# Filling a block-diagonal operand by copies within SBUF, and storing the results as one row, in a recommendation tower

## The chip, the cores and the metric

The kernel runs on one core of a Trainium2 chip. The metric is the time of one execution on the device, in microseconds; the kernel before has a median of 191.39 us over 3 runs (190.89 to 191.43).

## The reference, cut to what matters

For each of 512 samples, 50 embedding rows of 16 numbers are looked up, one per table; all pairs of them are multiplied (a Gram matrix, upper triangle), and the 1225 products go with 16 dense numbers through a small tower to one number per sample.

```python
e = stack([tbl_f[ids[:, f]] for f in range(50)], axis=1)       # 512 x 50 x 16
gram = einsum('bid,bjd->bij', e, e)[:, I_IDX, J_IDX]           # 512 x 1225
x = concatenate([gram, dense_ctx], axis=1)                     # 512 x 1241
h = relu(x @ W_top1 + b_top1)                                  # 512 x 512
h = relu(h @ W_top2 + b_top2)                                  # 512 x 256
out = h @ W_top3                                               # 512 x 1
```

## The kernel before, in words

**Two ways to the embeddings.** The 27 largest tables are gathered from HBM by 112 indirect DMAs issued by GpSimd (POOL): 14 blocks of 8 (`gathered[0]` to `gathered[13]`), 128 rows of 64 bytes each, into `emb`. The other 23 tables are short; their rows are picked in the first 45 us by one-hot matmuls (lines 303 and 590).

**Steps.** The 512 samples go in 16 steps of 32. In step k TensorE turns the gathered block that the step needs (`turn_step`, line 331, tile `tr`), ScalarE lays it out in `xt` (`place_left` and `lay_out`, lines 503 to 516; line 510 is what raises `xt_ready`), and then `bd` is made: for 8 sample groups o, the rows of `xt` that belong to group o stay, all others become zero. VectorE makes the first 5 or 6 groups with one multiplication by a mask (`spread`, line 633), ScalarE the others with 2 or 3 (line 521). `multiply(k)` (lines 410 and 412, 16 matmuls in the page's count) gives the Gram products in PSUM, and ScalarE and VectorE copy them to `z` (lines 558, 563, 698, 700). `bd` has two buffers (NBD = 2), so that of step k waits for the multiplication of step k-2.

**Order on TensorE.** Each engine runs its queue in order. The tables `middle` and `after` put the tower's parts before and after `multiply(k)`: `top1` (first layer, over 13 slices of `z`, in 6 chunks of samples), `turn` (transposes of `h1`), `top2` (second layer). For the steps in `EARLY` (1 to 7, and 12) the block is turned and laid out one step ahead; steps 8, 9, 10, 11, 13, 14 and 15 are turned just before their own `middle` part. Block 7 serves step 8, block 8 step 9, block 9 step 10, block 10 steps 11 and 12, block 11 step 13, block 12 step 14, block 13 step 15. The transpose of a block stands in TensorE's queue behind all that the step before left there.

**End.** `last(i)` on VectorE (lines 666 and 671) leaves the results of sample group i as a column of `y`. SP stores each of the 5 columns as soon as it is there (line 283): 64 or 128 partitions, 4 bytes each.

```python
            for i, chunks in enumerate(GROUPED):
                sp.wait_ge(y_ready, i + 1)
                at, n = CHUNKS[chunks[0]][0] * PER_STEP, samples(*chunks)
                sp.dma_start(out[at:at + n, :], y[0:n, i:i + 1]).then_inc(stored, 16)
```

Of the kernel before, what the change touches and what calls it, by code (L numbers as in the profile page):

```python
# [24 lines left out]
P = 128  # L25
FIELDS, DIM, BATCH = 50, 16, 512
# [100 lines left out]
def build(nc, table, idx, picked_ids, tabs_in, const_in, rest_in, zrow_in, corner_in, w1_in, w2_in, b2_in,  # L127
# [4 lines left out]
    with ExitStack() as ctx:  # L132
        def sb(name, shape, dt=fp32):
            return ctx.enter_context(nc.sbuf_tensor(name, shape, dt))
# [4 lines left out]
        def sem(name):  # L139
            return ctx.enter_context(nc.semaphore(name))  # L140
# [27 lines left out]
        h2w = sb("h2w", [P, H2])  # L168
        ones = sb("ones", [1, P])
        y = sb("y", [P, len(GROUPED)])  # L170

        tabs = w1[:, :, :].rearrange("p k n -> p (k n)")[:, 0:TABS * P].rearrange("p (g x) -> p g x", x=P)

# [44 lines left out]
        gathered = [sem(f"gathered{j}") for j in range(BLOCKS)]  # L218
        turned, flat_ready, xt_ready = sem("turned"), sem("flat_ready"), sem("xt_ready")
        bd_low, bd_high, h1_added = sem("bd_low"), sem("bd_high"), sem("h1_added")  # L220
        gram_ready, z_d, z_c, z_a, z_b = [sem(n) for n in ("gram_ready", "z_d", "z_c", "z_a", "z_b")]
        h1_ready, h1_copied, h1_turned, h1t_ready = sem("h1_ready"), sem("h1_copied"), sem("h1_turned"), sem("h1t_ready")
        h2_ready, h2_biased, y_ready, stored = sem("h2_ready"), sem("h2_biased"), sem("y_ready"), sem("stored")
        ones_ready = sem("ones_ready")
        block = ctx.enter_context(nc.Block())

        def samples(*chunks):
            return sum(len(CHUNKS[c]) for c in chunks) * PER_STEP
# [21 lines left out]
        @block.sync  # L250
        def _(sp):
            sp.dma_start(ids[:, :, :], idx).then_inc(ids_here, 16)

            sp.wait_ge(qh_ready, 1)
            sp.dma_start(scratch.rearrange("a (p x) -> p a x", p=P), qh8[:, :, :]).then_inc(scratch_ready, 16)
            sp.wait_ge(scratch_ready, 16)
            fields = scratch.rearrange("a (f b) -> a f b", b=BATCH)
            for i, f in enumerate(BATCHES):
                f = slice(f[0], f[-1] + 1)
                sp.dma_start(qh[:, :, f, :], fields[:, f, :].partition_broadcast(P)).then_inc(qh_here[i], 16)  # L260
                if i < 2:
                    sp.dma_start(tabs[:, TAB_PARTS[i + 1], :], tabs_in[:, TAB_PARTS[i + 1], :]).then_inc(tabs_here[i + 1], 16)
                if i == 0:
                    for j in range(P // QUAD):
                        own = fields[0, SHORTS + j:PICKED:4, :]
                        sp.dma_start(qb[QUAD * j:QUAD * (j + 1), 0:own.shape[0], :],
                                     own.partition_broadcast(QUAD)).then_inc(qb_here, 16)

            sp.wait_ge(lo_ready, 3)
            for i, part in enumerate(PIECES):  # L270
                sp.dma_start(w1[:, part, :], w1_in[:, part, :]).then_inc(w1_here[i], 16)
            sp.dma_start(w2[:, :, :], w2_in).then_inc(w2_here, 16)
            sp.dma_start(b2[:, :], b2_in.partition_broadcast(P)).then_inc(w2_here, 16)
            sp.dma_start(w3[:, :], w3_in.partition_broadcast(P)).then_inc(w2_here, 16)

            sp.wait_ge(masked_ready, PICKED)
            sp.dma_start(z[SPARE:P, :, :], rest_in).then_inc(rest_here, 16)
            sp.dma_start(z[NL:NL + 1, :, :], zrow_in).then_inc(rest_here, 16)
            sp.dma_start(z[39:NL, 11:13, :], corner_in).then_inc(rest_here, 16)
            for i, chunks in enumerate(GROUPED):  # L280
                sp.wait_ge(y_ready, i + 1)
                at, n = CHUNKS[chunks[0]][0] * PER_STEP, samples(*chunks)
                sp.dma_start(out[at:at + n, :], y[0:n, i:i + 1]).then_inc(stored, 16)
            sp.wait_ge(stored, 16 * len(GROUPED))

        @block.tensor
        def _(pe):
# [92 lines left out]
            def top2(i, start=0, stop=MS):  # L380

                n = samples(*GROUPED[i])
                if start == 0:
                    if i == 0:
                        pe.wait_ge(w2_here, 48)
                    elif i < len(GROUPED) - 1:
                        pe.wait_ge(h2_biased, i)
                    pe.wait_ge(h1t_ready, GROUPED[i][-1] + 1)
                for m in range(start, stop):
                    mm = nc.tensor.matmul(h2_of[i][0:n, 0:H2], h1t[:, i % 2, m, 0:n], w2[:, m, :],  # L390
                                          start=m == 0 and i < len(GROUPED) - 1, stop=m == MS - 1)
                if stop == MS:
                    mm.then_inc(h2_ready, 1)

            def start_with_bias():

# [4 lines left out]
                nc.tensor.matmul(h2_of[-1][0:n, :], ones[:, 0:n], b2[0:1, :], start=True, stop=False)  # L401

            def multiply(k):
                pe.wait_ge(bd_low, k + 1)
                pe.wait_ge(bd_high, k + 1)
                if k >= 2:
                    pe.wait_ge(z_a, k - 1)
                    pe.wait_ge(z_b, k - 1)
                for b in range(STEP):
                    nc.tensor.matmul(gram[0:NL, k % 2, b, 0:GROUPS * WL], xt[:, k, b, 0:NL],  # L410
                                     bd[:, k % NBD, :, b, FIELDS - WL:FIELDS], start=True, stop=True)
                    mm = nc.tensor.matmul(gram[RCOL:RCOL + NR, k % 2, b, 0:GROUPS * WR], xt[:, k, b, RCOL:RCOL + NR],  # L412
                                          bd[:, k % NBD, :, b, 0:WR], start=True, stop=True)
                mm.then_inc(gram_ready, 1)

            pe.wait_ge(const_here, 16)
            for g in range(PICKED):
                pick_rows(g)
                if g % PER == 1 and g > PER:
# [5 lines left out]
                      13: [(top1, 2, 12), (turn, 2)], 14: [(top1, 3, 4, 8)], 15: [(start_with_bias,), (turn, 3), (top1, 4, 0, 4)]}  # L425
            after = {2: [(top1, 0, 0, 4)], 3: [(top1, 0, 4, 8)], 4: [(top1, 0, 8)], 5: [(turn, 0)],
                     6: [(top1, 1, 0, 4)], 7: [(top2, 0)], 8: [(top1, 1, 7, 10)],
                     9: [(top1, 1, 12), (turn, 1)],
                     10: [(top2, 1), (top1, 2, 3, 5)], 11: [(top1, 2, 8, 9)], 12: [(top1, 2, 9, 12)],
                     13: [(top2, 2), (top1, 3, 0, 4)], 14: [(top1, 3, 8)],  # L430
                     15: [(top1, 4, 4), (top1, 5, 0, 4), (turn, 4), (top1, 5, 4), (top2, 3, 0, 1), (turn, 5),
                          (top2, 3, 1), (top2, 4)]}
            for k in range(STEPS):
                if k and k not in EARLY:
                    turn_step(k)
# [9 lines left out]
        def _(act):  # L445
# [67 lines left out]
            def lay_out(k, src):  # L513

                nc.scalar.copy(xt[:, k, :, RCOL:RCOL + GATHERED - 13], src[:, :, 13:])
                nc.scalar.copy(xt[:, k, :, RCOL + 37:RCOL + 37 + GATHERED - 26], src[:, :, 26:])
                if k >= NBD:
                    act.wait_ge(gram_ready, k - NBD + 1)
                act.wait_ge(xt_ready, k + 1)
                for o in range(lower(k), GROUPS):  # L520
                    cp = nc.scalar.mul(bd[:, k % NBD, o, :, :], xt[:, k, :, COLS:COLS + FIELDS],  # L521
                                       const[:, C_MASK + o:C_MASK + o + 1])
                cp.then_inc(bd_high, 1)
# [43 lines left out]
        @block.vector  # L567
        def _(dve):
            nc.vector.memset(ones[:, :], 1.0).then_inc(ones_ready, 1)
            dve.wait_ge(ids_here, 16)  # L570
            nc.vector.tensor_tensor(rows[:, :], ids[:, 0, :], ids[:, 1, :], ALU.add).then_inc(rows_ready, 1)

# [2 lines left out]
            nc.vector.tensor_scalar(qh32[:, 1, :], pid[:, :], LOW - 1, None, ALU.bitwise_and).then_inc(split, 1)  # L575
            dve.wait_ge(split, 2)
            nc.vector.tensor_copy(qh8[:, :, :], qh32[:, :, :]).then_inc(qh_ready, 1)
            def rest_of_tables(i):
                dve.wait_ge(hi_ready, i + 1)
                nc.vector.tensor_tensor(lo[:, TAB_PARTS[i], :], tabs[:, TAB_PARTS[i], :],  # L580
                                        hi[:, TAB_PARTS[i], :].bitcast(fp32), ALU.subtract).then_inc(lo_ready, 1)
# [42 lines left out]

            def spread(k):

                dve.wait_ge(xt_ready, k + 1)
                if k >= NBD:
                    dve.wait_ge(gram_ready, k - NBD + 1)
                shape = [P, lower(k), STEP, FIELDS]  # L630
                cols = xt[:, k, :, COLS:COLS + FIELDS].unsqueeze(1).to_broadcast(shape)
                own = const[:, C_MASK:C_MASK + lower(k)].unsqueeze(2).unsqueeze(3).to_broadcast(shape)
# [24 lines left out]
            def last(i):  # L657
# [11 lines left out]
                else:  # L669
                    biased = h2_of[i][0:n, :]  # L670
                nc.vector.scalar_tensor_tensor(out=h2w[0:n, :], in0=biased, scalar=0.0, in1=w3[0:n, :],  # L671
                                               op0=ALU.max, op1=ALU.mult, accum_out=y[0:n, i:i + 1]).then_inc(y_ready, 1)

            def split_z(c):
                if c > SPLIT[0]:
                    dve.wait_ge(h1_ready, c)
                at = CHUNKS[c][0] * PER_STEP
                for i in range(len(PIECES)):
# [4 lines left out]
            middle = {10: [(relu_h1, 1)], 13: [(relu_h1, 2)], 14: [(last, 2)], 15: [(relu_h1, 3)]}  # L683
            after = {3: [(split_w1, 0)], 4: [(split_w1, 1)], 5: [(relu_h1, 0), (split_w1, 2)],
                     6: [(split_w1, 3, 4)], 7: [(last, 0), (split_w1, 5, 6)], 8: [(split_w1, 7, 8, 9)],
                     9: [(split_z, 2), (split_w1, 10, 11, 12)], 10: [(last, 1)], 12: [(copy_h1, 2)],
                     13: [(split_z, 3)], 14: [(copy_h1, 3)],
                     15: [(relu_h1, 4), (relu_h1, 5), (last, 3), (last, 4)]}
            spread(0)
            for k in range(STEPS):  # L690
                if k and k not in EARLY:
# [72 lines left out]
```

## Time and profile before

| what | value |
|---|---|
| median of 3 runs | 191.39 us (190.89 to 191.43) |
| span of the profiled execution (the only time given for it) | 196.0 us |
| TensorE matmuls busy | 130.6 us (67%), 668 instructions |
| VectorE busy | 100.1 us (51%), 143 instructions |
| ScalarE busy | 87.4 us (45%), 202 instructions |
| GpSimd busy | 124.4 us (63%), 116 instructions |
| mean granted TensorE clock | 0.843 |

The share of the span says how long an engine had an instruction under way, not that the end waited for it. "Idle before, and what ended it" is printed behind an instruction in the timeline. A granted clock of 1.00 is 2.4 GHz, one of 0.50 is 1.2 GHz.

### The profile page before, as it was taken

Reading aid. Unit: us, or ns where it says so; the run is one execution under the profiler, and the core shown is the slowest. Engines: PE = TensorE matmul, PEld = TensorE weight load, DVE = VectorE, ACT = ScalarE, POOL = GpSimd, SP = SyncE. Lnnn points to the kernel's source line nnn. Section 1 sums busy time; section 2 is a strip of 40 time slices with the busy share of each in tenths; the row PEclk is TensorE's granted clock in tenths of the full one; section 3 lists DMA queues with packets and bytes.
Section 4 is the critical chain, followed back from the end, with each engine's and each line's share of the span. In section 5 each row is a group of like instructions: output and inputs, shape, how many; then the busy total and the mean of one; then the engine's idle time right before and its main releaser. Section 6 shows DMA issues by size and latency. Waiting matters only on the chain.

```text
span 196.0 us, 2024 instructions
## 1 busy us (share of the span) xinstructions
PE 130.6 (67%) x668; PEld 79.2 (40%) x668; DVE 100.1 (51%) x143; ACT 87.4 (45%) x202; POOL 124.4 (63%) x116
## 2 busy tenths in 40 slices
PE   0055999984982809459892776922997797299910
PEld 0032366553641507344540244712675675043500
DVE  1249998955681705946564239510465644035300
ACT  2225574348782607846480656301475643114100
POOL 2877887788887778788787878777877770000000
PEclk9998599996699796957999588885599999759985
DMA  6599799312001000000011000025000001000000
GB/s 159 117 345 369 240 376 397 99 8 49 5 3 10 5 7 5 5 7 5 7 8 6 5 7 7 7 6 7 10 7 5 7 5 2 0 3 0 0 0 0
DMA packets 7797, 11.32 MB, mean 58 GB/s; under 512 B 3120, under 2 KB 5840, under 8 KB 7528
## 3 DMA queue, kind: packets, MB, share of 16 engines
q1 hardware_dynamic: 3772, 9.54, 13.7%
q0 software_dynamic: 3584, 0.92, 8.0%
q10 hardware_dynamic: 432, 0.74, 1.4%
q8 instruction: 5, 0.08, 0.2%
q14 instruction: 4, 0.03, 0.0%
HBM read 11.17 MB, written 0.03 MB: 57 GB/s over the span
## 4 chain that ended last, share of the span: by engine, by line
POOL 62%; issue 17%; PE 8%; DMA 6%; POOLq 1%; DVE 0%; ACT 0%; DVEq 0%
POOL emb L246 62%; DMA emb<-in_table,rows 5%; PE h1p L358 2%; PE gram L358 1%; PE h1tp L377 1%; DMA ids<-in_idx 1%; PE gram L390 1%; PE gram L410 1%; PE h2p L390 1%; POOLq L132 1%; PE gram L401 1%; ACT h L529 0%; PE gram L412 0%; PE tr L331 0%; DVE h2w L671 0%
## 5 line engine op out<-in xcount | busy, mean ns | idle before, releaser
L246 POOL DMA_INDIRECT emb<-in_table,rows x112 | 124.2, 1109 | 36.8 <-issue 33.8
L633 DVE TENSOR_TENSOR bd<-xt,const 128x1000 f32<-128x1000 f32 (+1 forms) x16 | 20.9, 1304 | 39.2 <-ACT xt L510 36.5
L410 PE MATMUL gram<-bd,xt 128*63 128x192 f32 x128 | 32.7, 413 | 3.7 <-ACT bd L521 2.6
L412 PE MATMUL gram<-bd,xt 128*61 128x208 f32 x128 | 34.6, 427 | 0.0
L331 PE MATMUL tr<-const,emb 128*128 128x128 f32 x14 | 5.3, 379 | 33.9 <-DMA emb<-in_table,rows 33.9
L410 PEld LDWEIGHTS gram<-bd,xt 128*63 128x63 f32 x128 | 20.7, 173 | 14.2 <-issue 6.3
L358 PE MATMUL h1p<-w,z 128*128 128x512 f32 (+2 forms) x74 | 25.0, 694 | 0.1
L558 ACT COPY z<-gram 29x416 f32<-29x416 f32 x16 | 14.0, 874 | 24.8 <-PE gram L412 24.7
L698 DVE COPY z<-gram 31x352 f32<-31x352 f32 x16 | 12.2, 761 | 22.2 <-PE gram L412 22.1
L303 PE MATMUL gram<-onehot,hi 128*128 128x512 f32 x23 | 12.0, 521 | 14.9 <-DVE onehot L615 13.3
L412 PEld LDWEIGHTS gram<-bd,xt 128*61 128x61 f32 x128 | 20.3, 170 | 0.1
L503 ACT COPY flat<-tr 128x128 f32<-128x128 f32 x13 | 3.5, 269 | 35.1 <-PE tr L331 35.1
L590 DVE SCALAR_TENSOR_TENSOR masked<-z,const,gram 128x512 f32<-128x512 uint8 x23 | 16.9, 740 | 2.9 <-PE gram L303 2.9
L331 PEld LDWEIGHTS tr<-const,emb 128*128 128x128 f32 x14 | 2.2, 158 | 39.8 <-DMA emb<-in_table,rows 38.2
L521 ACT ACTIVATE bd<-xt,const 128x200 f32<-128x200 f32 x40 | 15.8, 451 | 0.0
L700 DVE COPY z<-gram 37x416 f32<-37x416 f32 x16 | 14.1, 884 | 2.1 <-ACT z L558 0.3
L563 ACT COPY z<-gram 39x416 f32<-39x416 f32 x16 | 14.0, 873 | 1.2 <-DVE z L698 0.8
L303 PEld LDWEIGHTS gram<-onehot,hi 128*128 128x128 f32 x23 | 5.2, 224 | 21.6 <-issue 14.7
L366 PE MATMUL h1p<-w_hi,z_lo 128*128 128x512 f32 x26 | 12.2, 469 | 1.1 <-DVE z_lo L680 1.1
L358 PEld LDWEIGHTS h1p<-w,z 128*128 128x128 f32 (+2 forms) x74 | 9.1, 171 | 8.3 <-issue 7.7
L368 PE MATMUL h1p<-w_hi,z_hi 128*128 128x512 f32 x26 | 11.4, 438 | 0.0
L367 PE MATMUL h1p<-w_lo,z_hi 128*128 128x512 f32 x26 | 11.4, 437 | 0.0
(71 smaller groups left out, 175.7 us busy)
## 6 DMA issues: line engine op xcount, KB each, us to landing
z<-scratch SPq DMA_DIRECT2D x3, 768.0 KB, 7.6
emb<-in_table,rows POOLq DMA_INDIRECT x112, 2.5
w<-in_w SPq DMA_DIRECT2D x1, 1536.0 KB, 10.0
w<-in_w SPq DMA_DIRECT2D x1, 1280.0 KB, 6.7
w<-in_w SPq DMA_DIRECT2D x2, 512.0 KB, 3.7
w<-in_tabs SPq DMA_DIRECT2D x1, 896.0 KB, 7.6
w<-in_tabs SPq DMA_DIRECT2D x1, 832.0 KB, 9.3
z<-scratch SPq DMA_DIRECT2D x1, 640.0 KB
```

Of the source, the lines that this page charges most:

```text
L246: pool.indirect_dma_start(out=emb[:, k, o * DIM:(o + 1) * DIM], out_offset=None, in_=table[:, :], in_offset=bass.IndirectOffsetOnAxis(ap=r ...
L303: mm = nc.tensor.matmul(pick[:, g % 4, :], part[:, at, :], moving, start=i == 0, stop=i == len(terms) - 1)
L358: mm = nc.tensor.matmul(h1_of[c][n * w:n * (w + 1), :], z[:, k, at:at + n], w1[:, k, :], start=k < ways, stop=k + ways >= K1 - spare)
L366: nc.tensor.matmul(h1p[:, :], z_lo[:, k, :], w1_hi[:, k, :], start=k == 0, stop=False)
L410: nc.tensor.matmul(gram[0:NL, k % 2, b, 0:GROUPS * WL], xt[:, k, b, 0:NL], bd[:, k % NBD, :, b, FIELDS - WL:FIELDS], start=True, stop=True)
L412: mm = nc.tensor.matmul(gram[RCOL:RCOL + NR, k % 2, b, 0:GROUPS * WR], xt[:, k, b, RCOL:RCOL + NR], bd[:, k % NBD, :, b, 0:WR], start=True ...
L521: cp = nc.scalar.mul(bd[:, k % NBD, o, :, :], xt[:, k, :, COLS:COLS + FIELDS], const[:, C_MASK + o:C_MASK + o + 1])
L558: nc.scalar.copy(z_at(96, RCOL + NR - 96, k, COLS), gram_at(96, RCOL + NR - 96, k, WR, COLS, COLS)).then_inc(z_c, 1)
L563: nc.scalar.copy(z_at(0, 39, k, COLS), gram_at(0, 39, k, WL, 11, COLS)).then_inc(z_a, 1)
L590: nc.vector.scalar_tensor_tensor(out=masked[:, g % NMK, :], in0=qh[:, 1, g, :], scalar=const[:, C_H:C_H + 1], in1=pick[:, g % 4, :], op0=A ...
L633: nc.vector.tensor_tensor(bd[:, k % NBD, 0:lower(k)], cols, own, ALU.mult).then_inc(bd_low, 1)
L700: nc.vector.tensor_copy(z_at(RCOL, 37, k, COLS), gram_at(RCOL, 37, k, WR, 0, COLS)).then_inc(z_b, 1)
```

## The change

`bd` is zeroed once by two memsets on VectorE. In steps 0 to 14 only the blocks on the diagonal are then written, each by its own DMA from `xt` in SBUF to `bd` in SBUF: 8 per step, 16 partitions x 4 x 50 numbers, all from SP. TensorE waits for the 8 of its step. Step 15 makes `bd` as before. The results are turned on TensorE (`turn_y`, a column of `y` to a row of PSUM), copied on VectorE into a row of SBUF (`lay_y`; the row lies in `emb`), and stored by one DMA of 512 numbers. Since `turn_y` writes beside the second layer's result in the same PSUM tile, `top2` gets a wait for `row_ready`.

```diff
+        yrow = emb[0:1, 0:BATCH // P, :].rearrange("p k x -> p (k x)")
...
-            for i, chunks in enumerate(GROUPED):
-                sp.wait_ge(y_ready, i + 1)
-                at, n = CHUNKS[chunks[0]][0] * PER_STEP, samples(*chunks)
-                sp.dma_start(out[at:at + n, :], y[0:n, i:i + 1]).then_inc(stored, 16)
-            sp.wait_ge(stored, 16 * len(GROUPED))
+            sp.wait_ge(bd_clear, NBD)
+            sp.wait_ge(small_ready, len(BATCHES))
+            for k in range(STEPS - 1):
+                sp.wait_ge(xt_ready, k + 1)
+                if k >= NBD:
+                    sp.wait_ge(gram_ready, k - NBD + 1)
+                for o in range(GROUPS):
+                    own = slice(o * DIM, (o + 1) * DIM)
+                    sp.dma_start(bd[own, k % NBD, o, :, :], xt[own, k, :, COLS:COLS + FIELDS]).then_inc(bd_here[k % NBD], 16)
+            sp.wait_ge(row_ready, len(GROUPED) - 1)
+            sp.dma_start(out.rearrange("b one -> one b"), yrow[:, :]).then_inc(stored, 16)
+            sp.wait_ge(stored, 16)
...
                     elif i < len(GROUPED) - 1:
                         pe.wait_ge(h2_biased, i)
+                        pe.wait_ge(row_ready, i)
...
+            def turn_y(i):
+
+                pe.wait_ge(y_ready, i + 1)
+                n = samples(*GROUPED[i])
+                nc.tensor.matmul(turned_at(i), y[0:n, i:i + 1], const[0:n, C_ID:C_ID + n],
+                                 start=True, stop=True).then_inc(y_turned, 1)
...
             def multiply(k):
-                pe.wait_ge(bd_low, k + 1)
-                pe.wait_ge(bd_high, k + 1)
+                pe.wait_ge(right_ready, k + 1)
+                if k < STEPS - 1:
+                    pe.wait_ge(bd_here[k % NBD], 16 * GROUPS * (k // NBD + 1))
+                else:
+                    pe.wait_ge(bd_low, 1)
+                    pe.wait_ge(bd_high, 1)
...
             nc.vector.memset(ones[:, :], 1.0).then_inc(ones_ready, 1)
+            nc.vector.memset(bd[:, 0], 0.0).then_inc(bd_clear, 1)
...
+            nc.vector.memset(bd[:, 1], 0.0).then_inc(bd_clear, 1)
...
             def spread(k):
+                if k < STEPS - 1:
+                    return
...
+            def lay_y(*groups):
+
+                dve.wait_ge(y_turned, groups[-1] + 1)
+                n = sum(samples(*GROUPED[i]) for i in groups)
+                at = CHUNKS[GROUPED[groups[0]][0]][0] * PER_STEP
+                nc.vector.tensor_copy(yrow[:, at:at + n], h2p[0:1, 256:256 + n]).then_inc(row_ready, 1)
```

`lay_out` on ScalarE returns in the same way before its masked copies, but for step 15. In the tables of TensorE `turn_y(0)` stands after step 9, `turn_y(1)` after 12, `turn_y(2)` after 14, `turn_y(3)` and `turn_y(4)` at the end; in those of VectorE `lay_y(0)` after step 10 ahead of `last(1)`, `lay_y(1)` after 12, `lay_y(2)` after 14, `lay_y(3, 4)` at the end.

SP's queue from the late loads on, before (`z<-in_...` are the loads that `z` gets after the picking):

```order
L277 DMA z<-in_rest 3x6656
L278 DMA z<-in_zrow 1x6656
L279 DMA z<-in_corner 24x1024
L283 DMA out<-y 64x1
L283 DMA out<-y 128x1 x3
L283 DMA out<-y 64x1
```

And with the change:

```order
L287 DMA z<-in_rest 3x6656
L288 DMA z<-in_zrow 1x6656
L289 DMA z<-in_corner 24x1024
L298 DMA bd<-xt 16x4x50 x120
L300 DMA out<-emb 1x512
```

The five small stores are gone; 120 copies, 8 for each of 15 steps, come in one queue, and the only store stands behind them.

TensorE's queue at step 10 before, from the last of its Gram matmuls to `top2(1)` (`h2p<-w,h1t`), with the semaphores waited for:

```order
L412 MATMUL gram<-bd,xt 61x208
L390 MATMUL h2p<-w,h1t 128x256 [waits h1t_ready,h2_biased]
L390 MATMUL h2p<-w,h1t 128x256 x3
L366 MATMUL h1p<-w_hi,z_lo 128x512
```

And with the change:

```order
L441 MATMUL gram<-bd,xt 61x208
L408 MATMUL h2p<-w,h1t 128x256 [waits h1t_ready,row_ready,h2_biased]
L408 MATMUL h2p<-w,h1t 128x256 x3
L383 MATMUL h1p<-w_hi,z_lo 128x512
```

`top2(1)` now also waits for `row_ready`, which VectorE raises with `lay_y(0)`, behind its two copies of the Gram products of step 10; what is queued behind it on TensorE is the rest of `top1(2)` and the transpose of block 10.

## Rows read from the trace of the kernel before

**Rows 1.** The page: span, busy time by engine, and the chain that ended last
```profile
span 196.0 us, 2024 instructions
...
PE 130.6 (67%) x668; PEld 79.2 (40%) x668; DVE 100.1 (51%) x143; ACT 87.4 (45%) x202; POOL 124.4 (63%) x116
...
POOL 62%; issue 17%; PE 8%; DMA 6%; POOLq 1%; DVE 0%; ACT 0%; DVEq 0%
```

**Rows 2.** Timeline, GpSimd: start us, us, engine line op out<-in [idle before <-releaser]
```profile
73.69 0.94 POOL L246 DMA_INDIRECT emb<-in_table,rows  x1 [0.30 <-issue]
74.93 2.17 POOL L246 DMA_INDIRECT emb<-in_table,rows  x1 [0.30 <-issue]
...
160.57 0.94 POOL L246 DMA_INDIRECT emb<-in_table,rows  x1 [0.30 <-issue]
```

**Rows 3.** Timeline, VectorE: a spread, and where copies of Gram products begin
```profile
74.87 1.41 DVE L633 TENSOR_TENSOR bd<-xt,const 128x1200 f32<-128x1200 f32 x1 [6.53 <-ACT xt L510]
...
101.66 0.75 DVE L698 COPY z<-gram 31x352 f32<-31x352 f32 x1 [1.72 <-PE gram L412]
...
161.79 0.78 DVE L698 COPY z<-gram 31x352 f32<-31x352 f32 x1 [1.43 <-PE gram L412]
...
187.40 0.07 DVE L671 DVE_READ_ACCUMULATOR h2w<-gram,w 64x1 f32 x1
```

**Rows 4.** Groups by line: time from issue to landing, gathers, then stores of y
```profile
DMA to landing us min/median/max: 2.2/2.5/9.7
...
DMA to landing us min/median/max: 6.0/7.2/9.1
```

**Rows 5.** Timeline, TensorE: transposes of gathered blocks
```profile
73.61 0.47 PE L331 MATMUL tr<-const,emb 128*128 128x128 f32 x1 [5.77 <-DMA emb<-in_table,rows]
97.03 0.33 PE L331 MATMUL tr<-const,emb 128*128 128x128 f32 x1 [0.51 <-DMA emb<-in_table,rows]
108.82 0.47 PE L331 MATMUL tr<-const,emb 128*128 128x128 f32 x1 [4.43 <-DMA emb<-in_table,rows]
135.77 0.47 PE L331 MATMUL tr<-const,emb 128*128 128x128 f32 x1 [7.01 <-DMA emb<-in_table,rows]
170.28 0.48 PE L331 MATMUL tr<-const,emb 128*128 128x128 f32 x1 [4.90 <-DMA emb<-in_table,rows]
```

**Rows 6.** Windows: PE, PEld, DVE, ACT, POOL busy, PEclk, DMA share, GB/s
```profile
86.00:89.00 3.00, 3.00 (x17) 2.16 (x16) 1.41 (x1) 2.67 (x9) 2.70 (x2) 0.50 0.07 6
108.80:113.80 5.00, 4.98 (x13) 2.25 (x15) 1.20 (x1) 3.54 (x11) 3.87 (x4) 0.50 0.05 5
143.10:144.80 1.70, 1.70 (x18) 1.29 (x17) 0.93 (x2) 1.04 (x2) 1.21 (x2) 1.00 0.07 5
176.70:187.00 10.30, 10.22 (x81) 4.57 (x80) 4.42 (x9) 3.00 (x4) 0.00 (x0) 1.00 0.00 0
```

**Rows 7.** Timeline, ScalarE: the copy that raises xt_ready in step 5
```profile
74.61 0.23 ACT L510 COPY xt<-flat 128x52 f32<-128x52 f32 x1
```

**Rows 8.** Timeline, SP's own queue
```profile
128.31 0.38 SPq L283 DMA_DIRECT2D out<-y  x1
...
186.10 1.88 SPq L283 DMA_DIRECT2D out<-y  x2
```

**Rows 9.** Groups by line: issues on SP, ns min/median/max, then landings of three
```profile
L279 SPq DMA_DIRECT2D z<-in_corner x1: 298/298/298, 43.7 to 43.7; - x1
L266 SPq DMA_DIRECT2D qb<-scratch x4: 432/464/828, 7.6 to 9.4; - x4
...
ids<-in_idx SPq DMA_DIRECT2D x1, 112.0 KB, 2.1
...
pid<-in_picked_ids ACTq DMA_DIRECT2D x1, 46.0 KB, 2.3
...
scratch<-qh SPq DMA_DIRECT2D x1, 23.0 KB, 2.9
```

**Rows 10.** DMA queues: packets, MB, share of 16 engines
```profile
q0 software_dynamic: 3584, 0.92, 8.0%
```

More of the change, by code:

```diff
@@ L220, in build @@
         bd_low, bd_high, h1_added = sem("bd_low"), sem("bd_high"), sem("h1_added")
+        bd_clear, right_ready = sem("bd_clear"), sem("right_ready")
+        bd_here = [sem(f"bd_here{i}") for i in range(NBD)]
         gram_ready, z_d, z_c, z_a, z_b = [sem(n) for n in ("gram_ready", "z_d", "z_c", "z_a", "z_b")]
@@ L224, in build, with turned_at @@
         ones_ready = sem("ones_ready")
+        y_turned, row_ready = sem("y_turned"), sem("row_ready")
         block = ctx.enter_context(nc.Block())
+        def turned_at(i):
+            n = samples(*GROUPED[i])
+            at = 256 + (P if i == len(GROUPED) - 1 else 0)
+            return h2p[0:1, at:at + n]
         def samples(*chunks):
@@ L393, in top2 @@
                     mm.then_inc(h2_ready, 1)
+            def turn_y(i):
+                pe.wait_ge(y_ready, i + 1)
+                n = samples(*GROUPED[i])
+                nc.tensor.matmul(turned_at(i), y[0:n, i:i + 1], const[0:n, C_ID:C_ID + n],
+                                 start=True, stop=True).then_inc(y_turned, 1)
             def start_with_bias():
@@ L427, in _ @@
                      6: [(top1, 1, 0, 4)], 7: [(top2, 0)], 8: [(top1, 1, 7, 10)],
-                     9: [(top1, 1, 12), (turn, 1)],
-                     10: [(top2, 1), (top1, 2, 3, 5)], 11: [(top1, 2, 8, 9)], 12: [(top1, 2, 9, 12)],
-                     13: [(top2, 2), (top1, 3, 0, 4)], 14: [(top1, 3, 8)],
+                     9: [(turn_y, 0), (top1, 1, 12), (turn, 1)],
+                     10: [(top2, 1), (top1, 2, 3, 5)], 11: [(top1, 2, 8, 9)], 12: [(turn_y, 1), (top1, 2, 9, 12)],
+                     13: [(top2, 2), (top1, 3, 0, 4)], 14: [(turn_y, 2), (top1, 3, 8)],
                      15: [(top1, 4, 4), (top1, 5, 0, 4), (turn, 4), (top1, 5, 4), (top2, 3, 0, 1), (turn, 5),
-                          (top2, 3, 1), (top2, 4)]}
+                          (top2, 3, 1), (top2, 4), (turn_y, 3), (turn_y, 4)]}
             for k in range(STEPS):
@@ L515, in lay_out @@
                 nc.scalar.copy(xt[:, k, :, RCOL:RCOL + GATHERED - 13], src[:, :, 13:])
-                nc.scalar.copy(xt[:, k, :, RCOL + 37:RCOL + 37 + GATHERED - 26], src[:, :, 26:])
-                if k >= NBD:
-                    act.wait_ge(gram_ready, k - NBD + 1)
+                nc.scalar.copy(xt[:, k, :, RCOL + 37:RCOL + 37 + GATHERED - 26], src[:, :, 26:]).then_inc(right_ready, 1)
+                if k < STEPS - 1:
+                    return
+                act.wait_ge(gram_ready, k - NBD + 1)
                 act.wait_ge(xt_ready, k + 1)
@@ L625, in spread @@
             def spread(k):
+                if k < STEPS - 1:
+                    return
                 dve.wait_ge(xt_ready, k + 1)
-                if k >= NBD:
-                    dve.wait_ge(gram_ready, k - NBD + 1)
+                dve.wait_ge(gram_ready, k - NBD + 1)
                 shape = [P, lower(k), STEP, FIELDS]
@@ L685, in _ @@
                      6: [(split_w1, 3, 4)], 7: [(last, 0), (split_w1, 5, 6)], 8: [(split_w1, 7, 8, 9)],
-                     9: [(split_z, 2), (split_w1, 10, 11, 12)], 10: [(last, 1)], 12: [(copy_h1, 2)],
-                     13: [(split_z, 3)], 14: [(copy_h1, 3)],
-                     15: [(relu_h1, 4), (relu_h1, 5), (last, 3), (last, 4)]}
+                     9: [(split_z, 2), (split_w1, 10, 11, 12)], 10: [(lay_y, 0), (last, 1)], 12: [(lay_y, 1), (copy_h1, 2)],
+                     13: [(split_z, 3)], 14: [(lay_y, 2), (copy_h1, 3)],
+                     15: [(relu_h1, 4), (relu_h1, 5), (last, 3), (last, 4), (lay_y, 3, 4)]}
             spread(0)
```

## The prediction

> **What bounds the kernel now.** I read the chain of waits first: 62% of it is GpSimd and 17% its issue gaps [rows 1], that is, 112 gathers one behind the other until the last is issued at 160.57 [rows 2]. Then GpSimd's own timeline: a gather takes 0.94 us with 0.30 between two, but some take about 2, and these lie where VectorE runs a spread: the one of 74.93 took 2.17 us beside the spread of 74.87 [rows 2, 3]. Summed over all 15 spreads of steps 0 to 14 (14 of them touch a longer gather), the excess over 0.94 is 13.3 us. Then the landings: gathers have a median of 2.5 us and a maximum of 9.7, the small stores of `y` a median of 7.2 [rows 4]. The last gather landed 9.7 us after its issue, right behind the store issued at 160.4, and block 10 was turned at 135.77 after an idle time of 7.01 us, right behind the store of 128.31 [rows 5, 8]. So before the change three things set the end: GpSimd, two late landings, and the tail from 170.28.
>
> TensorE is second. At 146.88 and 157.18 it turned blocks that had landed 5 us or more before, since its own queue was behind; it works without a gap over 1.1 us from 135.8 to 165.4. That matters here: whatever the gathers win, TensorE's queue has to be able to use.
>
> **Cost of the parts, in trace time.**
>
> *Spreads off VectorE and ScalarE, steps 0 to 14.* Their own 1.3 us each lie off the path. The gain is GpSimd's: 13.3 us, if nothing else holds it. The last gather would be issued at 147.3 and, landed 2.4 us later, block 13 would be there at 149.7. Block 7 would be there at 88.4 (in the trace 97.03, less 8.6 us of excess before it). The Trainium skill (SBUF — State Buffer, "Who interferes with whom") says that a VectorE operation with two SBUF inputs holds off GpSimd only where the latter reads SBUF, and infers that descriptor generation needs the write side alone; by that inference these gathers should not have been stretched, and the gain would be none. The trace goes with the first half: the gather reads its indices from SBUF, and was stretched.
>
> *Copies in place of spreads.* Here is the price. From the start of a block's transpose to a full `bd` the path was: transpose and layout to 74.84, 1.2 us after 73.61 [rows 5, 7], then 1.4 us of spread. Now it is those 1.2, then 8 issues on SP, then the landing of the eighth. An issue of such a shape isn't in the trace. The nearest are 0.30 us for 24 partitions of one run each and 0.46 for 32 partitions of several runs [rows 9]; with 0.04 between two I take 0.40 a copy and keep 0.30 and 0.50. A landing from SBUF to SBUF isn't there either: loads of 46 and 112 KB took 2.3 and 2.1 us from issue, a gather 1.5 after its generation (2.5 less 0.94) [rows 4, 9]; I take 2.0, nearest to the loads, and keep 1.5 and 2.9. So the latency L = 1.2 + 7 x 0.40 + 2.0 = **6.0 us** (4.8 to 7.6). TensorE has 2 to 3 us of first-layer work to put under it, so it idles some 3.5 us in each of steps 8, 9, 10, 11, 13 and 14. Step 12 is laid out early and its copies end 3.2 us behind those of step 11, under that step's multiplication.
>
> *Clock.* After idle times of 4 to 7 us the granted clock was at 0.50 for some 5 us (108.8 to 113.8, 86 to 89), the lower of its two levels, and at 1.00 under steady work [rows 6]. At 0.50 a step's 16 Gram matmuls take 3.0 us, at 1.00 1.65. I take 3.0 in all six steps, and 0.6 more for the work behind each.
>
> *Work behind each multiplication up to the next transpose.* From the start of the first copy of Gram products to the next transpose, less the idle time before it: after step 8 108.82 - 4.43 - 101.66 = 2.7 [rows 3, 5]; in the same way 2.9 (9), 3.3 (10), 4.5 (11 with 12), 5.8 (13), and 170.28 - 4.90 - 161.79 = 3.6 (14). Sum 22.8.
>
> *`top2(1)` waits for `row_ready`.* The two copies of step 10 (0.75 and 0.88 us, the second behind ScalarE's) and `lay_y(0)` come first: +2.2 us, with the rest of `top1(2)` and block 10's transpose queued behind. `lay_y(1)` and `lay_y(2)` are ready long before they are needed: nothing, hidden by the work of steps 12 to 14.
>
> *Sum up to the transpose for step 15.* TensorE turns block 7 at about 89.5 (landed 88.4; the steps before, too, pay 3 us of first latency in the opening burst, absorbed by waiting for blocks 4 to 7). Then 6 x 6.0 = 36.0, 6 x 3.0 = 18.0, 6 x 0.6 = 3.6, 22.8 and 2.2: **172.1**, against 170.28 in the trace. Block 13 has lain there since 149.7. The gain of GpSimd is all eaten by the latencies.
>
> *Tail.* From that transpose to the end of step 15's multiplication it was 6.5 us, at the lower clock; with TensorE busy up to it I take 4.4 (at least 3.8: layout 0.9, spread 1.2, multiplication 1.65). From there to the last result 10.8 us, which were already at 1.00 [rows 6]. So the last result is there at 172.1 + 4.4 + 10.8 = 187.3, against 187.47 [rows 3]. Two turns and a copy add 0.7 ahead of the store (a 128-column transpose is 0.33, a small copy 0.2; 0.4 to 1.2).
>
> *The store.* It was issued at 187.6 and the span ended at 196.0; the median landing of 7.2 leaves 1.2 behind it. Stored as a row it should land like the 92-byte rows of `scratch`, in 2.9 us [rows 9] (bounds 2.1, the load of ids, and 7.2, if the time belongs to `out` and not to 4-byte pieces). End: 188.0 + 2.9 + 1.2 = **192.1**, 3.9 under 196.0.
>
> *Memsets.* The first (1600 numbers, at most 1.9 us by the spread's 1.41 for 1200) lies before the indices land at 2.9; at worst 0.3 late. The second lies in an idle stretch of VectorE of 3.9 us; it may hold GpSimd for 1.2. Neither reaches the path, since the gathers now have slack.
>
> The median of the runs, 191.39, is 4.6 under the profiled span. I subtract this from the sum: **187.5**.
>
> **The rivals.**
>
> *B, short latency.* Issues at 0.30 and a landing of 1.5 give L = 4.8; 6 x 1.2 = 7.2 less, and idle times too short for the clock to fall take up to 6 more. The transpose for step 15 at about 159, the end at 179, median 174. For it: the copies are small, and 24 partitions took 0.30. Against: none of the loads of rows 9 landed under 2.1. The floor, with TensorE waiting for block 13 at 149.7, is some 167.
>
> *C, slower: SP's queue.* Each us of L counts six times, so the break-even is L = 6.0 + 3.9 / 6 = 6.65. With 0.50 a copy (as the loads of 32 partitions) and 2.5 of landing L = 7.2, the sum 199.3, median 195; with 2.9, 197. For it: 3-D shapes issued slowest in rows 9. Against: they were twice as wide.
>
> *D, slower by small pieces.* A copy reads 64 runs of 200 bytes; 8 of them give each of 16 DMA engines 32 pieces. The gathers' packets took 0.08 x 16 x 196 / 3584 = 0.07 us each [rows 10], so 2.2 us, under the 3.2 of issue. If a piece costs double, 4.5, and each set lands 1.3 later: +7.8, median 195. The Trainium skill (DMA: Bandwidth & Descriptors, "Specifications") says that below 512 bytes a transfer becomes a read-modify-write, which would be such a doubling; no row here shows it.
>
> *E, nothing to measure.* L near 6.6, or the store keeps its 7.2.
>
> **How the numbers follow.** A change under 0.3% can't be told from none here. My forecast, with 183 to 190.8 as its own range, 0.42; B 0.18; C 0.25; D 0.08; E 0.07. Faster: 0.42 + 0.18 = 0.60; same 0.07; slower 0.33. The range goes from B's 174 to C's 197 with a little more at each end: 173 to 199. It is wide because one unmeasured latency is multiplied by six.
>
> **What would show it.** In the new profile: gathers at 0.94 us beside steps 0 to 14 and the last issued near 147; SP issues of 0.36 us, `bd` complete 6 us after each transpose; TensorE idle 3 to 4 us ahead of the multiplications of steps 8 to 11, 13, 14, ended by a DMA; the granted clock at 0.50 behind these; the transpose for step 15 near 172 and waiting for TensorE's own queue, not for a gather; a gap of 2 us ahead of `top2(1)`; the store landing in 3 us. I am wrong if the transpose for step 15 again waits for its gather, if GpSimd is still stretched, or if the store takes 7 us.

## The result and the profile after

The changed kernel takes **213.14 us** (median of 4 runs, 212.50 to 214.51); the kernel before took 191.14 beside it. The ratio is 1.1245, 95% interval 1.1128 to 1.1363: slower by 12%, outside my range of 173 to 199. A ratio compares only those runs of each kernel that lie near its fastest; in some of the rounds below these were two of seven for the kernel before, which spreads from 188.42 to 197.08 over the study, so differences of 1 or 2% mean little there.

The page of the changed kernel, with the lines that answer to [rows 1] (busy time by engine, granted clock in tenths, the chain that ended last by engine):

```profile
span 212.7 us, 2102 instructions
...
PE 137.6 (65%) x678; PEld 86.6 (41%) x678; DVE 84.4 (40%) x134; ACT 73.7 (35%) x165; POOL 112.2 (53%) x116
...
PEclk9998599985555876958997959769859959958999
...
PE 57%; issue 21%; ACT 7%; DMA 7%; SPq 4%; DVE 2%; ACTq 0%
```

The chain has gone from GpSimd (62%) to TensorE (57%), with 21% of "issue", most of it TensorE waiting with no releaser that the profile names. GpSimd did get its gain. In its timeline, which answers to [rows 2], the gather of that moment takes 1.34 us where it took 2.17 (beside it VectorE still runs a 0.69 us operation of two tensors, line 629, that the change leaves alone), and the last one is issued 12 us earlier:

```profile
74.95 1.34 POOL L256 DMA_INDIRECT emb<-in_table,rows  x1 [0.30 <-issue]
...
148.59 0.94 POOL L256 DMA_INDIRECT emb<-in_table,rows  x1 [0.30 <-issue]
```

TensorE's timeline: transposes of gathered blocks (line 348), and the first Gram matmul of the step (line 439) with the idle time before it:

```profile
103.28 0.33 PE L348 MATMUL tr<-const,emb 128*128 128x128 f32 x1
110.78 0.35 PE L439 MATMUL gram<-bd,xt 128*63 128x192 f32 x1 [4.60 <-issue]
116.66 0.27 PE L348 MATMUL tr<-const,emb 128*128 128x128 f32 x1
124.57 0.55 PE L439 MATMUL gram<-bd,xt 128*63 128x192 f32 x1 [5.92 <-issue]
163.78 0.27 PE L348 MATMUL tr<-const,emb 128*128 128x128 f32 x1
171.21 0.55 PE L439 MATMUL gram<-bd,xt 128*63 128x192 f32 x1 [5.02 <-issue]
195.53 0.27 PE L348 MATMUL tr<-const,emb 128*128 128x128 f32 x1
```

From transpose to multiplication it is 7.5, 7.9 and 7.4 us in steps 8, 9 and 13. No transpose waits for a DMA: block 13 lay there from about 151 on and was turned at 195.53. The 120 copies as a group (ns min/median/max), and a stretch of the chain of waits: four of the 16 issues of the first burst (the second to fourth and the fifteenth), and the sixteenth from the start of its issue to its landing, which the chain prints as one piece:

```profile
L298 SPq DMA_DIRECT2D bd<-xt x120: 585/595/747, 46.0 to 185.6; - x120
```

```profile
46.84 0.60 SPq L298
47.48 0.59 SPq L298
48.12 0.59 SPq L298
...
55.16 0.59 SPq L298
55.79 1.93 DMA bd<-xt
```

An issue takes 0.595 us and comes every 0.64; the last lands 1.9 after the start of its own. Eight of them are 5.1 us of one queue in every step. The tail, timeline: the two last results' turn, the copy into the row, and the store:

```profile
210.48 0.27 PE L417 MATMUL h2p<-const,y 64*1 64x64 f32 x2 [0.21 <-DVE h2w L704]
210.79 0.35 DVE L712 COPY emb<-h2p 1x192 f32<-1x192 f32 x1 [0.36 <-PE h2p L417]
211.16 0.25 SPq L300 DMA_DIRECT2D out<-emb  x1
```

The span ends 1.5 us after this issue; before, it ended 8.4 after that of the last column.

### The profile page after: what moved, and what is told of

Same layout as the page of the kernel before. It is cut to its first block, busy times and chain, and to the rows that moved or that the text cites. A ratio compares the mean times of both kernels' runs of the same rounds, so it can differ in the third digit from the quotient of the medians.

```text
span 212.7 us, 2102 instructions
## 1 busy us (share of the span) xinstructions
PE 137.6 (65%) x678; PEld 86.6 (41%) x678; DVE 84.4 (40%) x134; ACT 73.7 (35%) x165; POOL 112.2 (53%) x116
## 4 chain that ended last, share of the span: by engine, by line
PE 57%; issue 21%; ACT 7%; DMA 7%; SPq 4%; DVE 2%; ACTq 0%
PE h1p L375 11%; PE gram L439 10%; PE gram L320 7%; PE gram L441 7%; SPq L298 4%; PE h1p L383 4%; PE h2p L408 4%; DMA w<-in_tabs 3%; PE h1p L384 3%; PE h1p L385 3%; PE h1p L334 2%; PE h1tp L394 2%; DMA scratch<-qh 1%; PE gram L375 1%; ACT z L593 1%
## 5 line engine op out<-in xcount | busy, mean ns | idle before, releaser
L256 POOL DMA_INDIRECT emb<-in_table,rows x112 | 112.0, 1000 | 37.1 <-issue 33.8
L439 PE MATMUL gram<-bd,xt 128*63 128x192 f32 x128 | 37.8, 462 | 53.1 <-issue 40.5
L439 PEld LDWEIGHTS gram<-bd,xt 128*63 128x63 f32 x128 | 23.0, 192 | 61.4 <-issue 56.6
L588 ACT COPY z<-gram 29x416 f32<-29x416 f32 x16 | 13.8, 862 | 86.1 <-PE gram L441 86.0
L441 PE MATMUL gram<-bd,xt 128*61 128x208 f32 x128 | 40.9, 487 | 0.0
L441 PEld LDWEIGHTS gram<-bd,xt 128*61 128x61 f32 x128 | 22.7, 190 | 0.1
L593 ACT COPY z<-gram 39x416 f32<-39x416 f32 x16 | 13.8, 862 | 0.4
L385 PE MATMUL h1p<-w_hi,z_hi 128*128 128x512 f32 x26 | 10.7, 412 | 0.0
L320 PE MATMUL gram<-onehot,lo 128*128 128x512 f32 x23 | 10.5, 458 | 0.0
L408 PE MATMUL h2p<-w,h1t 128*128 128x256 f32 (+1 forms) x32 | 9.0, 424 | 2.1 <-issue 2.1
L647 DVE TENSOR_SCALAR onehot<-z,const 128x512 fp32r<-128x512 uint8 x16 | 8.3, 522 | 2.6 <-DMA z<-scratch 2.6
L629 DVE TENSOR_TENSOR w_lo<-w,w_hi 128x512 fp32r<-128x512 f32 x13 | 8.5, 689 | 0.1
L408 PEld LDWEIGHTS h2p<-w,h1t 128*128 128x128 f32 (+1 forms) x32 | 6.0, 200 | 5.4 <-issue 4.2
```

The lines of the kernel that those rows point to most:

```text
L256: pool.indirect_dma_start(out=emb[:, k, o * DIM:(o + 1) * DIM], out_offset=None, in_=table[:, :], in_offset=bass.IndirectOffsetOnAxis(ap=r ...
L320: mm = nc.tensor.matmul(pick[:, g % 4, :], part[:, at, :], moving, start=i == 0, stop=i == len(terms) - 1)
L385: mm = nc.tensor.matmul(h1p[:, :], z_hi[:, k, :], w1_hi[:, k, :], start=False, stop=k == K1 - 1)
L593: nc.scalar.copy(z_at(0, 39, k, COLS), gram_at(0, 39, k, WL, 11, COLS)).then_inc(z_a, 1)
```

## The experiments

Theory 1: SP's issue of 0.64 us a copy is on the path of every step, and the row store is a gain that it hides. Rivals: the landing or the DMA engines set the latency; the row store is a part of the loss; the late landings before had another cause than the column stores. Spans are those of the profiled executions; a run's time lies about 2 us above its span. Other things being equal I compare spans, and give the ratio where rounds were run.

**Row store alone** (`row_only`): the changed kernel with the copies and memsets out and the spreads back.

```diff
-            for k in range(STEPS - 1):
...
-                    sp.dma_start(bd[own, k % NBD, o, :, :], xt[own, k, :, COLS:COLS + FIELDS]).then_inc(bd_here[k % NBD], 16)
...
-                if k < STEPS - 1:
-                    return
                 dve.wait_ge(xt_ready, k + 1)
```

> The row store alone, bd made by spreads as before. Theory 1 (the small column stores hold back the gathers issued next to them, and their own landing): block 13 is turned at about 163 to 166 instead of 170.3, block 10 near 131 instead of 135.8, the row lands in about 1.5 us instead of some 7; the span ends near 180, the time 7 to 14 us under the kernel before (ratio 0.93 to 0.96). Rival (the late landings have another cause, and only the last store gains): block 13 still near 170, the time 4 to 6 us under the kernel before (0.97 to 0.98).

181.97 us, ratio 0.9603 (0.9426 to 0.978); span 179.0. Timeline of TensorE, and the last gather on GpSimd:

```profile
129.32 0.33 PE L339 MATMUL tr<-const,emb 128*128 128x128 f32 x1
...
161.94 0.33 PE L339 MATMUL tr<-const,emb 128*128 128x128 f32 x1 [0.94 <-DMA emb<-in_table,rows]
```

```profile
159.62 0.95 POOL L256 DMA_INDIRECT emb<-in_table,rows  x1 [0.30 <-issue]
```

The last gather landed 2.3 us after its issue instead of 9.7, and block 10 was turned 6 us earlier than at 135.77 [rows 5]. Theory 1 holds, and half of the change is a gain, of 2 to 6%.

**Column stores at the end** (`late_stores`): the kernel before, with one wait more on SP.

```diff
+            sp.wait_ge(y_ready, len(GROUPED) - 1)
             for i, chunks in enumerate(GROUPED):
```

> The kernel before with its five column stores all issued at the end. Theory 1 (a column store holds back the landing of gathers issued near it): block 10 is turned near 130.5 in place of 135.8, block 13 within 2.5 us of its last issue, near 163 to 165; the end pays one store landing of 7 to 8 us as before, span 184 to 190. Rival: block 13 is again turned 7 us or more after its last issue, span 194 or more.

One run, 189.03 us, span 186.8. The kernel before took 188.57 to 194.10 beside it, so this run shows no sure gain in time; what it shows is the landings. Blocks 10 and 13 were turned at 129.9 and 162.2, the latter 2.4 us after the last issue at 159.87: with no store beside them, these gathers land in time. The stores (0.43 to 0.58 us to issue) landed after 5.4 to 7.0 us. So the column stores cost twice: gathers beside them land late, and the span ends 7.4 us after the last of them is issued (at 179.4), where it ends 1.5 us after the row's. The Trainium skill (DMA: Bandwidth & Descriptors, "Queues, rings and completion order") says that a semaphore increment lands only after every earlier write of that DMA engine, across its queues; with this agrees the last gather of the kernel before, which landed after 9.7 us beside a store that took 9.1.

**Copies alone** (`copies_only`): the changed kernel with `turn_y`, `lay_y` and their wait out, and each column stored behind the copies of step 9, 11 or 14, or at the end.

```diff
+                for i, late in ((0, 9), (1, 11), (2, 14)):
+                    if k == late:
+                        sp.wait_ge(y_ready, i + 1)
...
+                        sp.dma_start(out[at:at + n, :], y[0:n, i:i + 1]).then_inc(stored, 16)
```

> The copies alone, results stored as five columns, each as soon as SP's queue gets there. Theory 1: worse than the changed kernel by what the last column store costs over the row, 8.4 - 1.9 - 0.7, near 6 us: span about 218, ratio to the kernel before near 1.15. Rival (the row store with its turns and its extra wait is itself part of the loss): span at or under 212.

221.37 us, ratio 1.1694 (1.1479 to 1.1909); span 218.9, 6.2 over the changed kernel. The copies cost 17% and the row store gives back about 4. This trace has a column store beside gathers too, at 122.46. The gather issued at 123.00 landed after 4.5 us: late, yet before the store, which took 8.3. By the order of signals cited above it would have come behind the store if both ran on the same DMA engines, which no row shows. From 60 us on, gathers with no column store beside them landed in a median of 2.3 to 2.5 us and within 5.3; beside the four column stores that have gathers next to them, the latest took 4.5, 4.8, 7.9 and 9.7. That such a store delays them is shown; how it does, and why by such different amounts, stays open.

**Half the copies** (`half_copies`): groups 1, 3, 5 and 7 aren't copied and not waited for, so that half of the products are zero.

```diff
-                for o in range(GROUPS):
+                for o in range(0, GROUPS, 2):
```

> Only the 4 even groups are copied in each step, the other half of the block-diagonal form stays zero. Theory 1 (SP's issue of 0.64 us a copy is on the path of every step): the eighth copy's issue comes 2.6 us earlier, so each of steps 8, 9, 10, 11, 13 and 14 takes 2.6 us less (15.4 in all) and the opening steps 0 to 7 together some 8 to 12 less: span 186 to 191. Rival (the latency is the landing or the engines' small pieces, not the issue): 4 copies land nearly as late as 8, span over 205.

180.72 us (177.42 to 183.54), ratio 0.9361 (0.9111 to 0.961); the profiled execution, of 181.57 us, has a span of 179.7, 33.0 us less for 60 copies less, 0.55 us each. Block 7 was turned at 89.64 (103.28 with all), block 13 at 162.6 (195.53): 13.6 came from the opening and 19.3 from the six steps, where 15.4 were expected. In step 8 the idle time before the multiplication fell from 4.60 to 2.05 us, the 2.6 expected. The rest I put down to the clock (mean granted 0.915 against 0.807); it isn't separated. More than I expected, and on theory 1's side: 4 copies don't land nearly as late as 8. Half the copies are also half the pieces, though, so the next run has to part issue from data.

**Copies from two queues** (`two_queues`): groups 4 to 7 are issued by ScalarE.

```diff
+                    for o in range(GROUPS // 2, GROUPS):
+                        own = slice(o * DIM, (o + 1) * DIM)
+                        act.dma_start(bd[own, k % NBD, o, :, :], xt[own, k, :, COLS:COLS + FIELDS]).then_inc(bd_here[k % NBD], 16)
```

> The changed kernel with copies of groups 4 to 7 issued from ScalarE's queue, 0 to 3 from SP's. Theory 1 (the issue of one queue is the cost): the last issue of a step comes 2.6 us earlier as with half the copies, less up to 1 us a step for ScalarE's own time; span 180 to 192. Rival (both queues take turns at one generator, or the engines are the limit): the set still takes 7 us or more, span over 205.

One run, 190.37 us, span 188.5: 24 us gained with all 120 copies in place. The two queues' own rows at step 9, and ScalarE's group:

```profile
107.16 2.50 SPq L298 DMA_DIRECT2D bd<-xt  x4
107.22 2.76 ACTq L554 DMA_DIRECT2D bd<-xt  x4
```

```profile
L554 ACTq DMA_DIRECT2D bd<-xt x60: 592/617/848, 45.5 to 164.0; - x60
```

They issue side by side at nearly the full rate of each, and from the transpose to the multiplication of step 9 it is 5.6 us (106.11 to 111.67) where it was 7.9, so the engines weren't the limit, nor the pieces. The DMA queues' rows of the two pages give the price of a piece, first with the copies, then for the row store alone:

```profile
q1 hardware_dynamic: 12782, 11.08, 17.0%
```

```profile
q1 hardware_dynamic: 3182, 9.54, 15.1%
```

The 9600 packets more took 0.170 x 16 x 212.7 - 0.151 x 16 x 179.0 = 146 us of the engines together, 0.015 us each: by this estimate the 32 pieces that a step's copies give each engine take 0.5 us, not 2.2 or 4.5. Against half the copies 9 us are missing; ScalarE's queue now holds 2.5 us of issues a step, which I take for the cause and haven't separated.

**A flat source** (`flat_source`) and **a source in HBM** (`hbm_source`): one run of 200 constants in each partition, from SBUF or from HBM, so that other numbers are multiplied.

```diff
-                    sp.dma_start(bd[own, k % NBD, o, :, :], xt[own, k, :, COLS:COLS + FIELDS])
+                    sp.dma_start(bd[own, k % NBD, o].rearrange("p b x -> p (b x)"), const[own, 0:STEP * FIELDS])
```

(`const_in` in place of `const` for the second.)

> The same 120 copies, but each takes one run of 200 constants a partition in place of 4 runs of 50, so the numbers multiplied are others. If the shape (4 runs on one side) sets the issue time, an issue falls from 0.595 us to 0.30 to 0.40 and the span by 8 x 0.2 to 0.3 us a step, to 185 to 195. If any copy from SBUF to SBUF of 16 partitions costs this, it stays at 0.58 to 0.60 and the span at 213.

> 120 DMAs as in the changed kernel, to the same places, but each reads 200 constants a partition from HBM, so other numbers are multiplied. If it is the source in SBUF that makes an issue take 0.595 us, it falls to about 0.3 (as the late loads of z) and the span to 185 to 195. If a DMA of 16 partitions on this queue costs this in any case, it stays near 0.59 and the span is 208 to 215.

The issues as groups, first from SBUF, then from HBM:

```profile
L299 SPq DMA_DIRECT2D bd<-const x120: 507/589/1571, 46.3 to 183.5; - x120
```

```profile
L298 SPq DMA_DIRECT2D bd<-in_const x120: 310/420/618, 45.5 to 164.3; - x120
```

The four runs of 50 numbers don't matter (0.589 against 0.595 us, span 209.6 against 212.7); the source does: 0.420 from HBM, span 190.3. I had expected 0.3 there, so part of it stays unexplained; with the gap it is a copy every 0.46 us, inside the 0.30 to 0.50 that [rows 9] had led me to. Why a source in SBUF takes 0.17 us more on the queue stays open.

**Copies in steps 0 to 7 only** (`copies_to_7`): spreads from step 8 on, row store.

```diff
+LAID = 8
...
-            for k in range(STEPS - 1):
+            for k in range(LAID):
...
-                if k < STEPS - 1:
+                if k < LAID:
                     return
```

> Copies in steps 0 to 7, spreads from step 8 on. Theory 1 (every step behind the opening burst pays the whole latency, and a late start is made up as soon as the latency is gone): block 7 is turned at about 103 as in the changed kernel, then each of six steps is 4.9 us shorter, the transpose for step 15 comes at 158 to 163 and the span is 176 to 182. Rival (the 14 us lost in the opening stay lost): span 188 or more.

One run, 174.21 us, span 172.4, 40 us under the changed kernel and faster than the 176 to 182 expected. TensorE's timeline at step 8:

```profile
98.90 0.33 PE L349 MATMUL tr<-const,emb 128*128 128x128 f32 x1
99.06 2.74 PE L376 MATMUL h1p<-w,z 128*128 128x512 f32 x6
102.47 0.35 PE L440 MATMUL gram<-bd,xt 128*63 128x192 f32 x1 [0.67 <-DVE bd L667]
```

3.6 us from transpose to multiplication, 0.67 of it idle, against 7.5 and 4.60. Block 7 is still turned late (98.9; 96.4 with the row store alone), and yet block 13 is turned at 155.22, when it has just landed (the last gather was issued at 152.72). The opening's delay is made up as soon as the later steps are short. Up to step 7 this kernel is the changed one, and yet block 7 was turned 4.4 us earlier: from 60 to 70 us the granted clock was 0.66 where it was 0.50 in the changed kernel, from 80 to 85 us 1.00 where it was 0.60. So some 4 us of the changed kernel's late opening are clock in that one execution; with a flat source block 7 came at 98.7, with the copies alone at 102.9.

**The first results' copy earlier** (`row_early`), on the row store alone:

```diff
-                     9: [(split_z, 2), (split_w1, 10, 11, 12)], 10: [(lay_y, 0), (last, 1)], 12: [(lay_y, 1), (copy_h1, 2)],
+                     9: [(split_z, 2), (split_w1, 10, 11, 12), (lay_y, 0)], 10: [(last, 1)], 12: [(lay_y, 1), (copy_h1, 2)],
```

> The row store alone, with the copy of the first results moved ahead of step 10's copies of Gram products, so that top2(1) does not wait 2.1 us. The transpose for step 15 waits for its gather in the row store alone, so theory 1 expects the same time, within 0.5 us (span 178.5 to 179.5). Rival: TensorE's queue counts there too, and 1.5 to 2 us are gained.

182.47 us, beside 181.97 for the row store alone on another chip run; runs of it spread from 178.59 to 183.47, so a gain of 1 us can't be seen or ruled out. The profiled execution took 183.47 us, with a span of 181.7, over the 178.5 to 179.5 expected. Block 13 was turned at 162.97 after waiting 1.11 us for its gather, so TensorE's queue had no use for the time. Inconclusive in size, and no gain to speak of.

**Spreads with one tensor** (`row_scalar`), on the last kernel:

```diff
-                nc.vector.tensor_tensor(bd[:, k % NBD, 0:lower(k)], cols, own, ALU.mult).then_inc(bd_low, 1)
+                for o in range(lower(k)):
+                    op = nc.vector.tensor_scalar(bd[:, k % NBD, o, :, :], xt[:, k, :, COLS:COLS + FIELDS],
+                                                 const[:, C_MASK + o:C_MASK + o + 1], None, ALU.mult)
+                op.then_inc(bd_low, 1)
```

> As the kernel with the early copy of results, but each spread is 5 or 6 multiplications by a number per partition, with one SBUF tensor as input, in place of one multiplication of two tensors. Theory 1 (two SBUF inputs stretch the gathers): gathers stay at 0.94 us, the last is issued at 147 to 150, the end is set by TensorE's queue, span 168 to 175. Rival (any VectorE operation from SBUF to SBUF of this width stretches them): the last gather is issued at 158 or later, span 178 or more.

**172.16 us** (170.84 to 172.55), ratio 0.8944 (0.887 to 0.9019); span 170.7: the fastest kernel of the study. Step 9's spread on VectorE, and the gather that runs beside it; then a gather beside the spread of step 10, and the last one:

```profile
101.12 1.45 DVE L647 TENSOR_SCALAR bd<-xt,const 128x200 f32<-128x200 f32 x5 [4.11 <-ACT xt L526]
```

```profile
101.28 0.98 POOL L256 DMA_INDIRECT emb<-in_table,rows  x1 [0.30 <-issue]
...
113.32 1.70 POOL L256 DMA_INDIRECT emb<-in_table,rows  x1 [0.30 <-issue]
...
149.78 0.94 POOL L256 DMA_INDIRECT emb<-in_table,rows  x1 [0.30 <-issue]
```

Five multiplications in 1.45 us, and the gather keeps to 0.98 where one operation of two tensors gave it 2.17 [rows 2, 3]. Beside 13 of the 15 spreads of steps 0 to 14 no gather took over 1.0 us. Two did: 1.70 in step 10, beside five multiplications that took 1.24 us (112.97 to 114.21) and begun after the last operation of two tensors had ended at 112.79, and 2.97 in step 8 (at 89.21), beside two operations of two tensors and the spread behind them. So one tensor makes the stretch rare and does not rule it out; what sets these two apart wasn't tested. The last gather is issued at 149.78, 0.4 us from where it is with no spread on VectorE (the next run). Nearly the whole of GpSimd's gain is to be had without a single copy.

**All groups on ScalarE** (`act_all`), and **copies to step 7 with one-tensor spreads behind** (`copies_scalar`), both with the row store and the early copy:

```diff
-                for o in range(lower(k), GROUPS):
+                for o in range(GROUPS):
                     cp = nc.scalar.mul(bd[:, k % NBD, o, :, :], xt[:, k, :, COLS:COLS + FIELDS],
```

> Row store, and all 8 groups of the block-diagonal form made by ScalarE, which shares nothing with GpSimd: no spread on VectorE. Theory 1: gathers unstretched, last issued at 146 to 149; a set takes 3.2 us of ScalarE instead of 1.4, so 1.8 us more in each step that waits for it, 6 to 12 us in all behind row_scalar's 170.7 where that is bound by TensorE's queue: span 172 to 182. Rival: ScalarE becomes the bound (its Gram copies and first-layer splits queue behind), span over 185.

> Copies in steps 0 to 7, multiplications by a number per partition from step 8 on, row store, early copy of results. Theory 1: the late start of block 7 (103 in place of about 88) costs more than the unstretched gathers of the opening give, so it is not faster than row_scalar: span 170 to 174. Rival: it gains 2 us or more over row_scalar, span under 169.

The first took 175.05 us in one run (span 173.2, last gather issued at 149.40), the second 174.22 (172.68 to 174.56, span 172.1). Both lie in the ranges expected: once the gathers are nearly unstretched, where `bd` is made matters by 2 to 3 us, as long as it isn't in SP's queue at every step.

## Why the prediction was wrong

*GpSimd's gain: right.* Last issue forecast for 147.3, measured 148.59. That TensorE's queue would not be able to use it was right too: block 13 waited 44 us.

*The latency L: the step that failed, a term mis-sized.* I took 0.40 us a copy, with 0.50 as the upper end, from rows of loads out of HBM of other widths. It was 0.64, over the end. The landing was 1.9 (2.0 taken), the layout 1.1 (1.2). The six latencies were 7.5, 7.9, 8.4, 7.4, 7.4 and 7.4: 46.1 us in place of 36.0, **+10.1**. (In step 10 the layout took 1.8, since ScalarE first had the casts of `split_z(2)` to do.) Two queues showed that it is the issue, the flat source that it is not the runs, the source in HBM that some 0.17 us of each issue go with a source in SBUF.

*The opening: the other failed step.* I had "absorbed by waiting for blocks 4 to 7", with block 7 turned at 89.5. It was turned at 103.28, **+13.8**. Steps 0 and 1 need 16 copies, 10.2 us of SP's queue. Then a step laid out ahead has its transpose just before the multiplication of the step before, so that only that multiplication and one part of the tower hide its 7.5 us; in step 6, which has no transpose of its own, ScalarE lays the block out at 85.1, behind its copy of the first layer's result. TensorE's timeline has the waits before the multiplications of steps 1, 2, 4 and 6, 14.2 us together:

```profile
57.85 0.55 PE L439 MATMUL gram<-bd,xt 128*63 128x192 f32 x1 [1.73 <-DMA bd<-xt]
...
64.44 0.55 PE L439 MATMUL gram<-bd,xt 128*63 128x192 f32 x1 [3.14 <-ACT xt L545]
...
78.56 0.55 PE L439 MATMUL gram<-bd,xt 128*63 128x192 f32 x1 [3.65 <-issue]
...
92.34 0.55 PE L439 MATMUL gram<-bd,xt 128*63 128x192 f32 x1 [5.66 <-issue]
```

I had priced the latency for the six late steps and put it at nothing in the eight early ones, without a sum. With half the copies block 7 came 13.6 earlier. Of the 13.8 some 4 are clock in the profiled execution, by the 98.9 of the same opening in `copies_to_7`.

*The rest of the sum held.* Multiplications at the lower clock 17.7 us (18.0); the windows of the changed kernel (busy time of PE, PEld, DVE, ACT, POOL, then PEclk) show 0.50 in steps 9 and 10, and 1.00 in the tail, which answers to [rows 6]:

```profile
124.50:127.60 3.10, 3.03 (x18) 2.35 (x18) 0.00 (x0) 0.00 (x0) 2.49 (x3) 0.50 0.11 13
138.80:141.90 3.10, 3.03 (x16) 2.26 (x16) 0.01 (x1) 0.01 (x1) 2.49 (x3) 0.50 0.12 8
198.00:209.90 11.90, 11.82 (x101) 5.84 (x98) 4.51 (x10) 2.96 (x4) 0.00 (x0) 1.00 0.01 1
```

The work between was 28.4 (28.6 with the 2.2 of the new wait); that wait stands in the timeline as 2.12 us of idle time:

```profile
143.97 1.32 PE L408 MATMUL h2p<-w,h1t 128*128 128x256 f32 x5 [2.12 <-issue]
```

Step 15 from its transpose 4.2 (4.4), the tower's end 10.7 (10.8), turns and copy 0.74 (0.7). The store and what lies behind it took 1.5 where I had 4.1, -2.6. Together: 192.1 + 13.8 + 10.1 - 0.7 - 2.6 = 212.7, the measured span.

*From span to median.* I subtracted 4.6 us because the profiled execution lay that much over the median. That was the scatter of the kernel before, and not an offset: a run's time lies about 2 us above its own span, so the profiled execution, at a span of 196.0, was slower than every timed run of that kernel, and the changed kernel's median is 0.4 over its span. The subtraction moved the forecast away from the outcome: the sum of 192.1 with these 2 us is a kernel no faster than the 191.39 before. The landing of 9.7 us and the 3.9 to be gained were read from that slow execution too.

*The rivals.* C had the mechanism, its break-even of 6.65 us and its direction; at L = 7.7 its sum would have given about 202, and the opening was missing there as well. D fell with two queues: twice the issue rate, the set came sooner, and a piece took some 0.015 us. B's short landing of 1.5 was off by 0.4, and its issue of 0.30 was less than half of the 0.64. E's slow store of 7.2 did not come: the span ended 1.5 after the issue.

*The inference of the Trainium skill* (SBUF — State Buffer, "Who interferes with whom"), that a VectorE operation of two SBUF inputs leaves descriptor generation alone, was doubted with reason: replacing that operation by operations of one tensor took the stretch away beside 13 of 15 spreads.

## What to carry to other kernels

Work moved to a DMA queue is not free because the queue was idle: count issues by the measured pitch of that very kind, multiply by every step whose latency nothing hides, and include the steps that look as if they had slack. If VectorE stretches GpSimd's gathers, first change the operation (one SBUF tensor in place of two) and leave it where it is, and look at every gather afterwards. Small column stores in mid-run deserve a look even where nobody waits for them, since transfers issued next to them may land late.

## What the runs showed of the hardware

- An issue on SP took 0.595 us for a copy of 16 partitions within SBUF, 0.589 with one run a partition, 0.420 from HBM; 0.617 on ScalarE's queue, with both queues running at once.
- Stores of one number a partition landed after 5.4 to 9.1 us; a row of 512 numbers ended the span 1.5 us after its issue. The latest gather beside a column store landed 4.5 to 9.7 us after issue, the last one without a store 2.3.
- Five one-tensor multiplications of 128 x 200 took 1.24 to 1.45 us and left a gather at 0.98, but twice one took 1.70 and 2.97; one two-tensor multiplication of 128 x 1200 took 1.41 and left it at 2.17.
